# A graph attention kernel: score tiles of two heads by 512 queries, column sums by half chunks, and the output normalisation moved from VectorE to GpSimd and ScalarE

### What is the reference?

```
def L0(x, adj, ...):                       # 4 heads of 32
    q, k, v = x @ Wq.T + bq, x @ Wk.T + bk, x @ Wv.T + bv       # per head
    kc, vc = k, v in 8 chunks of 128 keys
    scores = clip(einsum('bhnd,bhjcd->bhnjc', q, kc) / sqrt(32), -10, 10)
    scores = where(mask == 0, -10, scores)
    attn = softmax(scores, axis=-1)        # within each chunk of 128 keys
    ctx = einsum('bhnjc,bhjcd->bhnd', attn, vc)                 # summed over chunks
    out = ctx @ Wo.T + bo + x
    return layernorm(out) * gamma + beta
def L1(h, adj, W, a):
    Wh = h @ W
    e = leaky_relu(Wh @ a[:D] + (Wh @ a[D:]).T, 0.2), masked with -inf
    return elu(softmax(e) @ Wh)
x = layernorm(x + L0(x, adj, ...))
x = layernorm(x + L1(x, adj, ...))         # the output
```

### Which lines change?

For graphs 1 to 7 a score tile now holds two heads by 512 queries, as it did for graph 0, so that the column sums of a chunk's first 512 queries need two clipped tiles and no longer four. TensorE's order of sums and products is shifted by half chunks, and the product of a chunk's first half comes ahead of the next chunk's scores. ScalarE's inverse and VectorE's scaling of chunks 0 to 4 move one tile ahead. For all graphs but the last, the statistics of the output norm stay on VectorE (at tiles 12 and 16 of the next first layer), the mean and variance go to GpSimd between its accumulating DMAs, one Ln and one Exp of ScalarE give the inverse deviation at tile 22, and ScalarE normalises eight blocks of 128x128 in the next "layers" stage, around the two copies of the transposed x. The stores of these outputs follow a stage later. For the last graph the old steps stay, with the first half's normalisation now behind the last join. The diff, cut to its core:

```
@@ -56,7 +56,6 @@
...
     E_SLOTS = 3
-    LAG = 2
     P_SLOTS = 2 * HEADS
...
@@ -239,17 +245,22 @@
...
         h_read = sem("h_read")
+        joined_stats = sem("joined_stats")
+        pool_chain = sem("pool_chain")
+        out_var_ready = sem("out_var_ready")
+        out_rstd_ready = sem("out_rstd_ready")
+        out_shift_ready = sem("out_shift_ready")
         out_ready = sem("out_ready")
...
         LOG_AT = {4 * j + 7: j for j in range(NT - 1)}
-        R_AT = {4 * j + (9 if j < NT - 3 else 8): j for j in range(NT - 2)}
-        SCALE_AT = {4 * j + (9 if j < NT - 3 else 8): j for j in range(NT - 2)}
+        R_AT = {4 * j + 8: j for j in range(NT - 2)}
+        SCALE_AT = {4 * j + 8: j for j in range(NT - 2)}
         SUMMED = NT - 3
-        TAIL_ACT = {0: ("elu", 6), 1: ("rstd", 0), 2: ("elu", 7), 11: ("rstd", 1)}
-        TAIL_DVE = {0: ("join", 6), 1: ("out", 0), 3: ("join", 7), 7: ("stats", 1), 8: ("variance", 1),
-                    12: ("out", 1)}
+        TAIL_ACT = {0: ("elu", 6), 2: ("elu", 7), 22: ("out_rstd", 0)}
+        TAIL_DVE = {1: ("join", 6), 3: ("join", 7), 12: ("stats", 0), 16: ("stats", 1)}
+        OUT_VARIANCE, OUT_SHIFT = 3, 4
...
@@ -299,10 +310,13 @@
...
                     stack(i + 1)
-                store(i, 0)
+                if i:
+                    store(i - 1, 0)
+                    store(i - 1, 1)
                 if i < B - 2:
                     load_x(i + 2)
-                store(i, 1)
+            store(B - 1, 0)
+            store(B - 1, 1)
             sp.wait_ge(out_stored, 32 * B + 16)
...
@@ -335,10 +349,41 @@
...
+            steps = [0]
+
+            def chain(ins):
+                steps[0] += 1
+                ins.then_inc(pool_chain, 1)
+                pool.wait_ge(pool_chain, steps[0])
+
+            def out_variance(i):
+
+                first, second = out_stats[:, :, 1], out_stats[:, :, 4]
+                pool.wait_ge(joined_stats, i * 2 + 2)
+                pool.tensor_tensor(out_halves[:, 0, :], first, second, ALU.add)
+                pool.tensor_tensor(out_halves[:, 2, :], out_stats[:, :, 2], out_stats[:, :, 5], ALU.add)
+                chain(pool.tensor_tensor(out_halves[:, 1, :], first, second, ALU.subtract))
+                pool.tensor_scalar(out_mean[:], out_halves[:, 0, :], 0.5, None, ALU.mult)
+                chain(pool.tensor_tensor(out_halves[:, 3, :], out_halves[:, 1, :], out_halves[:, 1, :],
+                                         ALU.mult))
+                chain(pool.tensor_scalar(out_halves[:, 1, :], out_halves[:, 3, :], F / 4, None, ALU.mult))
+                pool.tensor_tensor(out_var[:], out_halves[:, 1, :], out_halves[:, 2, :], ALU.add
+                                   ).then_inc(out_var_ready, 1)
+
+            def out_shifts(i):
+                pool.wait_ge(out_rstd_ready, i + 1)
+                chain(pool.tensor_tensor(out_halves[:, 0, :], out_mean[:], out_rstd[:], ALU.mult))
+                pool.tensor_scalar(out_shift[:], out_halves[:, 0, :], -1.0, None, ALU.mult
+                                   ).then_inc(out_shift_ready, 1)
+
             def batch(i):
...
                 for j in range(1, SUMMED + 1):
+                    if i and j == OUT_VARIANCE:
+                        out_variance(i - 1)
+                    elif i and j == OUT_SHIFT:
+                        out_shifts(i - 1)
                     pool.wait_ge(u_scaled, i * (NT + 1) + j + 1)
...
@@ -372,11 +417,21 @@
...
-            def save_xT(i):
-                for half in range(NH):
-                    s = slice(half * HALF, (half + 1) * HALF)
-                    act.wait_ge(xT_ps, i * 2 + half + 1)
-                    act.activation(xT[:, s], ps[0][:, s], ACT.Copy).then_inc(xT_ready, 1)
+            def save_xT(i, half):
+                s = slice(half * HALF, (half + 1) * HALF)
+                act.wait_ge(xT_ps, i * 2 + half + 1)
+                act.activation(xT[:, s], ps[0][:, s], ACT.Copy).then_inc(xT_ready, 1)
+
+            def out_tiles(i, which):
+
+                act.wait_ge(out_shift_ready, i + 1)
+                act.wait_ge(out_stored, i * 32 + 16)
+                for t in which:
+                    b = slice(t * P, (t + 1) * P)
+                    ins = act.activation(out_sb[:, b], h1[:, b], ACT.Identity, bias=out_shift[:, t:t + 1],
+                                         scale=out_rstd[:, t:t + 1])
+                    if t % (NT // 2) == NT // 2 - 1:
+                        ins.then_inc(out_ready, 1)
...
@@ -438,10 +493,16 @@
...
                 if not last:
-                    save_xT(i + 1)
-                rstd_of(i * 4 + 1)
+                    save_xT(i + 1, 0)
+                if i:
+                    out_tiles(i - 1, range(0, 3))
+                if not last:
+                    save_xT(i + 1, 1)
+                if i:
+                    out_tiles(i - 1, range(3, NT))
+                rstd_of(i * 2 + 1)
                 act.wait_ge(shift_ready, i + 1)
-                act.wait_ge(rstd_ready, i * 4 + 1)
+                act.wait_ge(rstd_ready, i * 2 + 1)
                 for t in range(NT // 2, NT):
...
@@ -456,7 +517,7 @@
...
                     save_v(i + 1, ps_rest)
-                rstd_of(i * 4 + 2, dst=rstd_x[:, :, 0])
+                rstd_of(i * 2 + 2, dst=rstd_x[:, :, 0])
                 if not last:
...
@@ -495,10 +556,18 @@
...
                                    ).then_inc(elu_ready, 1)
+                elif step == "out_rstd":
+                    act.wait_ge(out_var_ready, i + 1)
+                    act.activation(out_ln[:], out_var[:], ACT.Ln, bias=eps_col[:], scale=1.0 / F
+                                   ).then_inc(act_chain, 1)
+                    steps[0] += 1
+                    act.wait_ge(act_chain, steps[0])
+                    act.activation(out_rstd[:], out_ln[:], ACT.Exp, scale=-0.5).then_inc(out_rstd_ready, 1)
                 elif step == "rstd":
-                    rstd_of(i * 4 + 3 + n, slice(n * NT // 2, (n + 1) * NT // 2))
-
-            save_xT(0)
+                    rstd_of(i * 2 + 3 + n, slice(n * NT // 2, (n + 1) * NT // 2))
+
+            save_xT(0, 0)
+            save_xT(0, 1)
...
@@ -531,7 +600,7 @@
...
             layers(B - 1, True)
-            for step in TAIL_ACT.values():
+            for step in (("elu", 6), ("rstd", 0), ("elu", 7), ("rstd", 1)):
                 second_end(B - 1, *step)
...
@@ -569,8 +638,8 @@
...
-            def scores(i, j, h):
-                g = j * HEADS + h
+            def scores(i, j, half, pair):
+                g = j * HEADS + 2 * half + pair
                 if g == 0:
...
@@ -580,12 +649,11 @@
...
                     pe.wait_ge(exp_ready, i * NT * HEADS + g - 1)
-                if j == 0:
-                    pe.wait_ge(k_stacked[h], i * 4 * 16)
-                for half in range(NH):
-                    s = slice(half * HALF, (half + 1) * HALF)
-                    mm = pe.matmul(ps[g % 2][:, s], k_st[:, h, j * P:(j + 1) * P], q_st[:, h, s],
-                                   start=True, stop=True)
+                for h in (2 * pair, 2 * pair + 1):
+                    if g < 2:
+                        pe.wait_ge(k_stacked[h], i * 4 * 16)
+                    mm = pe.matmul(ps[pair][:, h % 2 * HALF:(h % 2 + 1) * HALF], k_st[:, h, j * P:(j + 1) * P],
+                                   q_st[:, h, half * HALF:(half + 1) * HALF], start=True, stop=True)
                 mm.then_inc(scores_ready, 1)
...
@@ -606,9 +674,7 @@
...
                 def probs(j, h, half):
-                    if i == 0:
-                        return slot(j * HEADS + 2 * half + h // 2)[:, h % 2 * HALF:(h % 2 + 1) * HALF]
-                    return slot(j * HEADS + h)[:, half * HALF:(half + 1) * HALF]
+                    return slot(j * HEADS + 2 * half + h // 2)[:, h % 2 * HALF:(h % 2 + 1) * HALF]
...
@@ -628,10 +694,7 @@
...
                 def sums(j, half):
-                    if i == 0:
-                        pe.wait_ge(probs_ready, j * HEADS + 2 * half + 2)
-                    elif half == 0:
-                        pe.wait_ge(probs_ready, i * NT * HEADS + (j + 1) * HEADS)
+                    pe.wait_ge(probs_ready, i * NT * HEADS + j * HEADS + 2 * half + 2)
                     if half == 0:
...
@@ -644,18 +707,21 @@
...
-                for g in range(EARLY, NT * HEADS + HEADS + LAG, 2):
+                for g in range(EARLY, NT * HEADS + HEADS + 2, 2):
                     if g < NT * HEADS and i == 0:
...
                     elif g < NT * HEADS:
-                        for n in (g, g + 1):
-                            scores(i, n // HEADS, n % HEADS)
-                    for n in (g, g + 1):
-                        j, piece = divmod(n - HEADS - LAG, HEADS)
-                        if j >= 0 and piece < 2:
-                            sums(j, piece)
-                        elif j >= 0:
-                            times_v(j, piece - 2)
+                        for pair in range(2):
```

(58 more changed lines are left out.)

### Where does the old version spend its time?

The page is one execution under the profiler, slowest core; times in us unless marked ns, Lnnn a source line. Parts: engine busy times, 40 slices in busy tenths (PEclk is TensorE's granted clock), DMA queues, the critical chain, the costliest instruction groups (busy, mean ns, idle before and its releaser), DMA issues.

```text
span 807.7 us, 13840 instructions
## 1 busy us (share of the span) xinstructions
PE 726.1 (90%) x5077; PEld 421.3 (52%) x5085; DVE 722.5 (89%) x1499; ACT 648.9 (80%) x892; POOL 64.1 (8%) x84
## 2 busy tenths in 40 slices
PE   6599989998989999899989998999998998989795
PEld 4222675336843378335863368533783347733485
DVE  2788898999899988998989989999889999899786
ACT  5588697986988788897888969888688978889474
POOL 0101000010101001010010100001010100101000
PEclk9699999999999999999999999999999999999788
DMA  7514375244644286152851537434572428515100
GB/s 258 133 27 88 70 180 122 59 85 103 163 89 88 56 176 139 53 99 59 183 144 40 101 82 177 98 65 80 131 164 60 92 54 186 131 30 99 27 1 26
DMA packets 40978, 81.11 MB, mean 100 GB/s; under 512 B 6096, under 2 KB 23504, under 8 KB 40912
## 3 DMA queue, kind: packets, MB, share of 16 engines
q0 software_dynamic: 10368, 37.75, 22.8%
q1 hardware_dynamic: 29680, 42.29, 21.9%
q10 hardware_dynamic: 864, 0.20, 0.1%
HBM read 8.92 MB, written 4.19 MB: 16 GB/s over the span
## 4 chain that ended last, share of the span: by engine, by line
PE 39%; DVE 29%; ACT 18%; issue 9%; DMA 4%; SPq 0%; DVEq 0%; ACTq 0%; POOLq 0%
DVE p_sb L830 7%; DVE e_sb L830 6%; PE ps_rest L642 6%; PE ps_u L733 5%; PE ps_u L627 5%; ACT p_sb L472 5%; PE ps L721 4%; PE ps L587 4%; ACT p_sb L466 4%; DMA acc<-u_sb 3%; DVE u_sb L815 3%; PE ps L600 2%; ACT p_sb L405 2%; DVE p_sb L946 2%; DVE u_sb L892 2%
## 5 line engine op out<-in xcount | busy, mean ns | idle before, releaser
L405 ACT ACTIVATE p_sb<-ps 128x1024 f32<-128x1024 f32 x184 | 178.8, 1027 | 15.8 <-PE ps L587 8.2
L830 DVE SCALAR_TENSOR_TENSOR p_sb<-p_sb,clip_t 128x1024 f32<-128x1024 f32 x161 | 188.3, 1215 | 0.0
L587 PE MATMUL ps<-q_st,k_st 128*128 128x512 f32 x448 | 141.5, 427 | 12.3 <-ACT p_sb L405 7.7
L627 PE MATMUL ps_u<-p_sb,v_sb 128*32 128x512 f32 x736 | 119.8, 597 | 11.6 <-DVE acc L815 7.0
L587 PEld LDWEIGHTS ps<-q_st,k_st 128*128 128x128 f32 x448 | 73.5, 189 | 105.3 <-ACT p_sb L405 66.8
L733 PE MATMUL ps_u<-u_sb,p_sb 128*128 128x128 f32 x1024 | 124.9, 275 | 0.0
L642 PE MATMUL ps_rest<-p_sb,ones 128*32 128x512 f32 x736 | 121.8, 602 | 0.0
L733 PEld LDWEIGHTS ps_u<-u_sb,p_sb 128*128 128x128 f32 x1024 | 120.3, 192 | 1.3
L466 ACT ACTIVATE p_sb<-p_sb,sd_col 128x1024 f32<-128x1024 f32 x64 | 73.2, 1144 | 23.8 <-DVE row_max L946 23.8
L721 PE MATMUL ps<-ident,p_sb 128*128 128x128 f32 x512 | 69.9, 279 | 21.0 <-ACT p_sb L472 20.5
L414 ACT ACTIVATE u_sb<-ps_rest 128x1024 f32<-128x1024 f32 (+1 forms) x72 | 66.6, 925 | 25.0 <-PE ps_rest L642 25.0
(11 more groups left out here) (119 smaller groups left out, 912.1 us busy)
## 6 DMA issues: line engine op xcount, KB each, us to landing
acc<-u_sb POOLq DMA_DIRECT2D x40, 512.0 KB, 4.5
q_st<-u_sb SPq DMA_DIRECT2D x112, 128.0 KB, 2.4
k_st<-u_sb SPq DMA_DIRECT2D x112, 128.0 KB, 2.4
xb_sb<-rows POOLq DMA_DIRECT2D x16, 512.0 KB, 4.5
xb_sb<-x_sb POOLq DMA_DIRECT2D x16, 512.0 KB, 6.3
x_sb<-in_x SPq DMA_DIRECT2D x8, 512.0 KB, 4.2
out_dram<-u_sb SPq DMA_DIRECT2D x16, 256.0 KB, 2.3
u_sb<-in_adj SPq DMA_DIRECT2D x4, 512.0 KB, 8.3
```

The source lines that it names most:

```text
L405: act.activation(slot(g), ps[g % 2][:], ACT.Exp, scale=SCALE).then_inc(exp_ready, 1)
L587: mm = pe.matmul(ps[g % 2][:, s], k_st[:, h, j * P:(j + 1) * P], q_st[:, h, s], start=True, stop=True)
L627: mm = pe.matmul(ps_u[d, s], v_sb[:, j, d], probs(j, h, half), start=True, stop=True)
L830: dve.scalar_tensor_tensor(out=slot(g), in0=slot(g), scalar=LO, in1=clip_t[:, j, :], op0=ALU.max, op1=ALU.min).then_inc(probs_ready, 1)
```

### How fast was the old version?

| what | value |
|---|---|
| median of 3 runs | 808.55 us (807.97 to 808.84) |
| the profiled execution | 809.66 us |
| span in its trace | 807.7 us |
| PE busy | 726.1 us (90%) |
| VectorE (DVE) busy | 722.5 us (89%) |
| ScalarE (ACT) busy | 648.9 us (80%) |
| GpSimd (POOL) busy | 64.1 us (8%) |
| chain that ended last | PE 39%, DVE 29%, ACT 18%, issue 9%, DMA 4% |

### What was predicted before the run?

VectorE was taken to bound the first half of a graph's first layer, TensorE the second; 0.96, 0.86, 0.48 and about 0.1 made 2.4 us per graph, seven times, 17 us: 791.5 us, range 783 to 801.

### Did it help?

The edit cost 0.6% of the run time.

The changed kernel took 813.98 us as the median of ten runs (810.40 to 816.85), against 809.1 us for the kernel before beside it: a ratio of 1.006, with a 95% interval of 1.0044 to 1.0077. It is slower by 0.6%.

A forecast was written before the change was run, and what follows sets the result against it.

The forecast's parts named there:

- small variance steps: Twelve per graph, moved from VectorE to GpSimd: they lie between DMAs and off the path, so no cost was counted.
- the half-chunk order: TensorE's sums in a graph's first layer: half a run of sums (0.96 us) fills the hole ahead of them.
- the hole ahead of the sums: TensorE before its column sums start at 135.87 us: filled by half a run of sums, 0.96 us per graph.
- the lowered clock: First run of 16 sums takes 2.78 us against 1.92 later, at granted clock 0.93: 0.86 us per graph gained.
- the lighter VectorE: VectorE loses about 3 us per graph, worth only what TensorE still waits for its scaling: 0.48 us.
- ScalarE's eight blocks: Normalisations at 0.375 us each, 3 us per graph, should just fit ScalarE's idle time before the logarithm and x copies.
- The strongest way to the other side: Blocks and earlier inverse delay ScalarE, TensorE gets new holes, 21 us lands on the path: 821 us; slower 0.07.
- the short wait of 0.48 us: At 152.26 a product on TensorE waits 0.48 us for VectorE's scaling; counted as gained in each of seven graphs.

### Why was the prediction wrong?

The prediction counted 2.4 us less in each of seven graphs, 17 us; the kernel became 4.9 us slower. Three steps failed.

The main cause of the slower time is GpSimd. The prediction said that its small variance steps lie between DMAs and off the path; that is the step that failed most. With the same variance on VectorE, and nothing else changed, the kernel took 802.1 us, 0.9918 of the kernel before, where with GpSimd it took 814.0, 1.006: 1.42%, 11.5 us. The trace shows the way. ScalarE's program has the inverse deviation between two exponentials, so its wait for GpSimd (11.7 us in seven graphs, up to 2.5 at a time) holds the score tiles, and TensorE stands up to 1.83 us. GpSimd was late because its first step lasted 4.51 us in each of the seven graphs, as long as four of VectorE's clips, and other steps as long as one or two clips more, while the same kind of step took 0.20 us under VectorE's scaling, which reads PSUM. That the clips hold GpSimd up is read from these times; no run changed the clips' operands. The Trainium skill, SBUF — State Buffer, "Who interferes with whom", states that "a DVE instruction with two SBUF inputs contends with a GpSimd instruction that reads SBUF"; the clip has two inputs in SBUF, and the trace agrees with 4.51 us against 0.20. The Trainium skill, Perfetto Trace Analysis, "GPSIMD Engine Instruction", calls such spans unreliable and advises the spacing of starts: that is 4.48 us here (159.56 to 164.04).

The second step that failed is the gain of the half-chunk order, counted as 0.96 us for the hole ahead of the sums and 0.86 for the lowered clock, 1.8 us in each of seven graphs. The sums do start two tiles earlier. But the 0.86 was read in the one graph of seven that had the lowered clock: the run of 16 sums lasts 2.78 us there, and 1.86, at a granted clock of 1.00, in the others. And the prediction put at nothing, in its sum, that the order also calls each chunk's product half a step earlier, into the one PSUM buffer that VectorE must first scale out. With the inverse early enough for that, the inverse splits a pair of exponentials, and every second score pair takes 1.45 us, not 1.20 (five such pairs in the second graph; graph 0 takes 2.6 us more). With the inverse one tile later the product waits, 20.2 us in all, and the kernel took 813.9 us, though ScalarE no longer waited for GpSimd. With the variance on VectorE, and TensorE's old order and the later inverse put back, the kernel took 798.8 us, 3.4 us less than with the new order. So this term is nothing or slightly negative, where 12.7 us were counted. The inverse early, put alone into the kernel before, cost 1.85%, about 15 us (824.9 us).

The third is a size: the lighter VectorE. The prediction gave it 0.48 us per graph, what TensorE waited for VectorE's scaling in that same second graph. In the six other graphs it waited 1.8 us, 11.5 in all seven. With TensorE's old order and the variance on VectorE this wait is gone, and the kernel was at 0.9876 of the kernel before, 10 us or 1.4 us per graph, though 4 us more went into a wait for the last accumulating DMA. That kernel also has the other tile form and the later stores, and no run takes these apart. The steps add up: 1.24% less by what is left with the old order, 0.42% more by the new order with its inverse, 1.42% more by GpSimd, together 0.6% more.

Right was that ScalarE's eight blocks fit into the next stage: they take 3.3 us, the logarithm behind them waits for nothing, and all that lies outside start and first layers takes 163.3 us against 163.5 before.

The strongest way to the other side that the prediction gave, 821 us, was half of the right kind: it had the earlier inverse delaying ScalarE where scores wait, and new holes in TensorE's order, but it put the loss on ScalarE's blocks. The cause that cost most, GpSimd's steps, was named only as harmless.

Open is why the changed kernel's wait for GpSimd is 1.06 us in four graphs and 2.5 in three. The step that lasts 2.51 us in the three starts 0.07 us ahead of a clip (164.99 and 165.06 in the second graph) and takes 0.23 us in the four, where it starts 0.07 or 0.08 us ahead of one too (260.83 and 260.90 in the third).

### What carries over to other kernels?

When an order moves one step earlier on the bounding engine, follow the loop through the one buffer that it reuses, and count what now stands between its two ends on every engine: here the loop lost 0.25 us per chunk with the inverse early, and up to 0.97 with the inverse late. Before a row is counted seven times, look for it in all seven graphs: the sums at the lowered clock and the short wait of 0.48 us were those of one graph alone. A step that goes to an idle engine is not off the path while an engine in program order waits for its result. Before giving GpSimd arithmetic, look at what VectorE reads meanwhile: a variance that took VectorE 0.73 us per graph cost 11.5 us of the whole on GpSimd.

### What did the runs show of the hardware that was not expected?

Small GpSimd steps did not slip in between VectorE's clips reliably: the first step stayed for the whole run of four, 4.51 us, in all seven graphs of the changed kernel. And behind one of its three holes of 1.83 us on TensorE the clock was lowered, so that this hole was followed by a further loss. In graph 7 the matmuls behind it, from PE's timeline, and the stretch's row (us, PE, PEld, DVE, ACT, POOL, PEclk, DMA share, GB/s):

```profile
741.78 1.55 PE L693 MATMUL ps_u<-p_sb,v_sb 128*32 128x512 f32 x8
...
743.08 1.95 PE L705 MATMUL ps_rest<-p_sb,ones 128*32 128x512 f32 x8
```

```profile
738.00:748.00 10.00, 8.17 (x48) 2.51 (x40) 6.84 (x7) 7.08 (x10) 3.73 (x6) 0.83 0.39 75
```

Eight of them take 1.55 and 1.95 us, not 1.06, at a granted clock of 0.83 in the stretch; behind the same hole in graph 1 (169.32) and in graph 6 (644.59) eight take 1.06 us. No row here tells the cases apart, and so it is not shown that the hole lowered the clock.
